# Two plain attentions of a macaron network: from a loop over sequences to a two-pass pipeline on 32-row tiles

### What does this kernel compute?

```python
def L0_attn(x, Wq, Wk, Wv, norm_w, Wo, bo, diff_weight):      # E = 128, H = 8, F = 8
    qs = (x @ Wq.T).reshape(b, s, 8, 2, 8)
    ks = (x @ Wk.T).reshape(b, s, 8, 2, 8)
    vs = (x @ Wv.T).reshape(b, s, 8, 16)
    scores = jnp.einsum('bqhif,bkhif->ibhqk', qs, ks) * 8 ** -0.5
    atts = softmax(scores, axis=-1)
    att = atts[0] - diff_weight * atts[1]
    o = jnp.einsum('bhqk,bkhe->bqhe', att, vs)
    rms = rsqrt(mean(o * o, axis=(-2, -1), keepdims=True) + eps)
    return ((o * rms * norm_w).reshape(b, s, 128) @ Wo.T + bo) * (1.0 - diff_weight)

def L1_attn(x, Wk, Wq, Wo, bo):                               # 16 heads of 8
    k, q, v = heads(x @ Wk), heads(x @ Wq), heads(x @ Wk)
    attn = softmax(einsum('bhqd,bhkd->bhqk', q, k) * 128 ** -0.5, axis=-1)
    return merge(einsum('bhqk,bhkd->bhqd', attn, v)) @ Wo + bo

x = x + L0_attn(layernorm(x), ...)      # after the first stack
x = x + L1_attn(layernorm(x), ...)      # after the first gated MLP
```

### What was edited?

Both attentions are unrolled over the sequences into a software pipeline; every engine's program is one list of pieces for a step `i`, in which several sequences are at different places. The four copies of q are gone: q and k of a sequence lie in 32-row groups, two heads of 8 features in each with a spare row, and a scores matmul uses the 32 rows of one group alone. q is kept twice, each copy with the other head's rows scaled to zero. A first pass gives the scores of sequence s+1 with queries on the partitions, from which VectorE takes the negated maxima. Those are transposed and added into the spare row of q (k holds 1 there). A second pass, of sequence s, gives the scores less their maximum with keys on the partitions, so that ScalarE's exponential can go straight into the values matmul. The row sums are made by GpSimd, which adds the two key halves, and a ones matmul; the division comes last, on the output of 256 columns. Values and sums use 32-column tiles, four positions in turn. In the differential attention the factor on the output is folded into the output weights.

```diff
+                def scores(s, k):
+                    v = k // 4
+                    c, h = v // 2, v % 2
+                    n = s + 1
+                    first, second = n < SEQS, s >= 0
...
+                        if 16 * n + k >= 2:
+                            pe.wait_ge(S["amax"], att(n, 16, k - 1))
...
+                        if 16 * s + k >= 2:
+                            pe.wait_ge(S["aexp"], att(s, 16, k - 1))
+                    for t in range(2):
+                        if first:
+                            r = slice(32 * S_ROW[k % 4], 32 * S_ROW[k % 4] + 32)
+                            a = pe.matmul(QB[k % 2][:, TOKENS * t:TOKENS * t + TOKENS], qz[r, n % 3, h, c, P * t:P * t + P], kp[r, n % 3, c, :],
+                                          start=True, stop=True, skip_group_check=True)
+                        if second:
+                            r = slice(32 * T_ROW[k % 4], 32 * T_ROW[k % 4] + 32)
+                            b = pe.matmul(TB[k % 2][:, TOKENS * t:TOKENS * t + TOKENS], kp[r, s % 3, c, P * t:P * t + P], qz[r, s % 3, h, c, :],
+                                          start=True, stop=True, skip_group_check=True)
...
+                def minima(s, v):
...
+                        last = pe.transpose(SB[1][:, P * t:P * t + P], nmz[:, v, t, :], ident[:, :])
...
+                def values(s, v):
...
+                    for kb in range(2):
+                        for g in range(4):
+                            u = 2 * g + v // 2 if kind == DIFF else 4 * g + v
+                            o = OB[0][32 * g:32 * g + 32, TOKENS * (v % 2):TOKENS * (v % 2) + TOKENS] if kind == DIFF else OB[s % 2][32 * g:32 * g + 32, 0:TOKENS]
+                            last = pe.matmul(o, vpad[s % 2][:, kb, u, :], PT[:, slot(v, g), TOKENS * kb:TOKENS * kb + TOKENS],
+                                             start=(v == 0 and kb == 0), stop=(v == WAVES - 1 and kb == 1), skip_group_check=True)
...
+                def totals(s, v):
...
+                        last = pe.matmul(o, onesv[:, v // 2 if kind == DIFF else v, :], PS[:, slot(v, g), :],
+                                         start=(kind == DIFF and v == 0), stop=(v == WAVES - 1), skip_group_check=True)
...
+                def take_q(s):
...
+                    for h in range(2):
+                        act.activation(qz[:, s % 3, h, :, :], SB[0][:, :].rearrange("p (t n) -> p t n", t=2), ACT.Identity,
+                                       scale=hv[:, 2 * kind + h:2 * kind + h + 1]).then_inc(S["aevq"], 1)
...
+                def exponential(s, k):
...
+                    act.activation(PT[:, k % 8, :], TB[k % 2][:, :], ACT.Exp).then_inc(S["aexp"], 1)
...
+                def half_sums(s, k):
...
+                    t = PT[:, k % 8, :].rearrange("p (a q) -> p a q", a=2)
+                    gp.tensor_tensor(PS[:, k % 8, :], t[:, 0, :], t[:, 1, :], ALU.add).then_inc(S["aps"], 1)
...
+                def maximum(s, k):
...
+                    c = 32 * S_ROW[k % 4] + 16 * (v % 2) + 8
+                    dve.tensor_reduce(nmz[:, v, :, c], QB[k % 2][:, :].rearrange("p (t k) -> p t k", t=2), AX.X, ALU.max, negate=True).then_inc(S["amax"], 1)
...
+                def lower(s, v):
+                    dve.wait_ge(S["anm"], att(s, 4, v + 1))
+                    t = qz[:, s % 3, v % 2, v // 2, :]
+                    dve.tensor_tensor(t, t, SB[1][:, 0:TOKENS], ALU.add).then_inc(S["aadd"], 1)
...
+                def invert(s, half=0):
...
+                        dve.reciprocal(sqd[:, 2, c], sqd[:, 1, c]).then_inc(S["arec"], 1)
...
+                        dve.reciprocal(orc, OB[s % 2][:, TOKENS:2 * TOKENS]).then_inc(S["arec"], 1)
...
+                for i in range(-3, SEQS + 3):
...
+                        if has(0) or has(-1):
+                            scores(i, 5)
+                        if has(0):
+                            values(i, 0)
+                        if has(2):
+                            if has(-2):
+                                pe.wait_ge(S["aevq"], att(i + 2, 2))
+                            elif has(2):
+                                pe.wait_ge(S["aon2"], i - 2 + 1)
+                            output(i - 2)
+                        if has(0) or has(-1):
+                            scores(i, 6)
+                        if has(0):
+                            totals(i, 0)
+                            minima(i, 3)
```

More of the change, by code:

```diff
@@ L61, in shape_constants, with halves @@
     return (np.ascontiguousarray(tabs, np.float32), np.ascontiguousarray(mask, np.float32),
-            np.eye(P, dtype=np.float32))
+            np.eye(P, dtype=np.float32), halves())
+def halves():
+    d = np.arange(P) % 32
+    low, high = (d < WIN // 2).astype(np.float64), (d >= WIN // 2).astype(np.float64)
+    scale = [8.0 ** -0.5, float(P) ** -0.5]
+    one = (d % (WIN // 2) == 8).astype(np.float64)
+    return np.ascontiguousarray(np.stack([low * scale[0], high * scale[0], low * scale[1], high * scale[1], one], 1), np.float32)
 def macaron(nc, x, w, cst, out):
@@ L222, in macaron, with att_count, att, slot @@
         DHS = [16, 8]
[L223 to L236, removed]
+        WAVES = 4
+        S_ROW, T_ROW = (0, 1, 2, 3), (2, 3, 0, 1)
+        ZEROED = 3
+        def att_count(kind):
+            def att(s, k=1, part=None):
+                return (kind * SEQS + s) * k + (k if part is None else part)
+            return att
+        def slot(v, g):
+            return (4 * v + T_ROW.index(g)) % 8
+        def seq_cols(t, s):
+            gq, jq = divmod(s, QUADS)
+            return t[:, gq, 1:1 + WINDOWS, jq * WIN:jq * WIN + WIN]
         nat = xs[:, :, :].rearrange("p b (t e) -> p (b t) e", e=P)
@@ L391, in _ @@
             gp.sem_inc(S["tab"], 4 * EARLY)
-            gp.sem_inc(S["a_rs"], 1)
             def attention(kind, N0, xb):
-                power(N0)
[L396 to L399, removed]
+                att = att_count(kind)
+                last = 2 * (kind + 1) * STEPS - 1
@@ new lines, in attention @@
+                gp.wait_ge(S["pv"], upto(last))
+                gp.wait_ge(S["rot3"], upto(last, 2))
+                gp.memset(vpad[0], 0.0)
+                gp.memset(xsf, 0.0)
+                gp.memset(rotf[:, 0:512], 0.0).then_inc(S["az"], 1)
+                gp.memset(onesv, 0.0).then_inc(S["az"], 1)
+                gp.wait_ge(S["az"], ZEROED * kind + 2)
+                d = 16 if kind == DIFF else 8
+                for k in range(32 // d):
+                    o = gp.memset(onesv[:, k, d * k:d * k + d], 1.0)
@@ new lines, in attention, with gather @@
+                o.then_inc(S["az"], 1)
+                power(N0)
+                gp.wait_ge(S["n_out"], (1 if kind == DIFF else 3) * BATCHES)
+                ycen = cen[:, :, :].rearrange("p (h g) (w c) -> p g h w c", g=GROUPS, w=4)
+                def gather(s):
+                    gq, jq = divmod(s, QUADS)
+                    if s >= 2:
+                        for n in ("apq", "apk", "apw"):
+                            gp.wait_ge(S[n], att(s - 2))
+                    gp.tensor_copy(ys[:, s % 2, :].rearrange("p (h w i) -> p h w i", h=2, i=WIN),
+                                   ycen[:, gq, :, :, jq * WIN:jq * WIN + WIN]).then_inc(S["ays"], 1)
@@ new lines, in has @@
+                def has(off):
+                    return 0 <= i - off < SEQS
+                for i in range(-3, SEQS + 3):
+                    if kind == DIFF:
+                        if has(0):
+                            half_sums(i, 13)
+                            half_sums(i, 14)
+                        if has(1):
+                            root(i - 1)
+                        if has(0):
+                            half_sums(i, 15)
+                        if has(-1):
+                            half_sums(i + 1, 0)
+                        if has(-3):
+                            gather(i + 3)
+                        if has(-1):
+                            half_sums(i + 1, 1)
+                            half_sums(i + 1, 2)
+                            half_sums(i + 1, 3)
+                            half_sums(i + 1, 4)
+                            half_sums(i + 1, 5)
+                            half_sums(i + 1, 6)
+                            half_sums(i + 1, 7)
+                            half_sums(i + 1, 8)
+                            half_sums(i + 1, 9)
+                            half_sums(i + 1, 10)
+                            half_sums(i + 1, 11)
+                            half_sums(i + 1, 12)
+                    else:
+                        if has(0):
+                            half_sums(i, 6)
+                            half_sums(i, 7)
+                            half_sums(i, 8)
+                            half_sums(i, 9)
+                        if has(-3):
+                            gather(i + 3)
+                        if has(0):
+                            half_sums(i, 10)
+                            half_sums(i, 11)
```

(240 more changed lines are left out.)

446 lines of the change are left out of this document (307 added, 139 removed).

### What does the profiler show before the change?

How to read it: one execution, slowest core, us unless ns; L and a number is a source line. 1 busy time by engine, 2 the same in 40 slices (tenths; PEclk the granted TensorE clock), 3 DMA queues, 4 the chain that set the end, 5 groups by cost and what they waited for, 6 DMA issues and landing times.

```text
span 4279.7 us, 169117 instructions
## 1 busy us (share of the span) xinstructions
PE 3987.9 (93%) x65073; PEld 2784.4 (65%) x65073; DVE 3378.8 (79%) x6465; ACT 2963.1 (69%) x6765; POOL 2335.9 (55%) x3577
## 2 busy tenths in 40 slices
PE   6999999999999996787789999999999999879998
PEld 3677777777777774555467777777777777645554
DVE  6888888888888885666578888888888888745554
ACT  4777777777777774455467777777777777626653
POOL 5777777777777772000267777777777777500000
PEclk9999999999999998999899999999999999979999
DMA  2111111111111110000011111112111121100000
GB/s 68 36 49 40 33 51 34 50 39 34 50 35 49 40 33 28 0 0 0 10 42 30 51 38 47 42 30 53 36 48 41 30 54 34 32 1 0 0 0 10
DMA packets 122195, 138.81 MB, mean 32 GB/s; under 512 B 44156, under 2 KB 66552, under 8 KB 121976
## 3 DMA queue, kind: packets, MB, share of 16 engines
q1 hardware_dynamic: 122104, 137.59, 12.6%
HBM read 35.76 MB, written 1.05 MB: 9 GB/s over the span
## 4 chain that ended last, share of the span: by engine, by line
PE 83%; issue 12%; DVE 2%; ACT 1%; POOL 1%; DVEq 0%; DMA 0%; ACTq 0%; POOLq 0%; SPq 0%
PE QB L545 24%; PE TB L551 17%; PE OB L616 8%; PE SB L590 6%; PE OB L605 6%; PE OB L640 6%; PE OB L659 3%; PE OB L751 3%; PE SB L762 2%; PE QB L740 1%; PE OB L635 1%; PE TB L740 1%; PE TB L623 1%; PE OB L629 1%; PE QB L725 0%
## 5 line engine op out<-in xcount | busy, mean ns | idle before, releaser
L407 POOL TENSOR_TENSOR t<-t 128x512 f32<-128x512 f32 x768 | 979.2, 1276 | 504.1 <-DVE t L1154 504.1
L545 PE MATMUL QB<-wqkv,xst 128*128 128x512 f32 x2304 | 1182.6, 610 | 28.7 <-DVE t L1154 17.9
L431 POOL TENSOR_TENSOR t<-t,rn 128x1024 f32<-128x1024 f32 x384 | 738.7, 1924 | 30.0
L901 ACT ACTIVATE sq<-QB 128x512 f32<-128x512 f32 x768 | 444.5, 592 | 222.1 <-PE QB L545 168.9
L1151 DVE TENSOR_TENSOR t<-QB,rot 128x512 f32<-128x512 f32 x768 | 513.5, 669 | 33.9 <-ACT sq L901 33.3
L1154 DVE TENSOR_TENSOR t<-QB,rot 128x512 f32<-128x512 f32 x768 | 522.1, 680 | 7.9 <-POOL t L407 7.8
L1162 DVE TENSOR_REDUCE ss<-sq 128x8 f32<-128x512 f32 x768 | 511.2, 676 | 2.8
L545 PEld LDWEIGHTS QB<-wqkv,xst 128*128 128x128 f32 x2304 | 386.4, 191 | 182.6 <-issue 106.9
L551 PE MATMUL TB<-ident,t 128*128 128x128 f32 x3072 | 415.4, 278 | 4.5 <-POOL t L431 2.9
L551 PEld LDWEIGHTS TB<-ident,t 128*128 128x128 f32 x3072 | 334.6, 141 | 111.4 <-issue 84.0
L929 ACT ACTIVATE pT<-TB 128x512 f32<-128x512 f32 x384 | 208.6, 595 | 233.2 <-PE TB L551 233.2
(11 more groups left out here) (187 smaller groups left out, 7493.7 us busy)
## 6 DMA issues: line engine op xcount, KB each, us to landing
vj<-xs SPq DMA_DIRECT2D x1536, 64.0 KB, 2.0
wqkv<-L_ffn_Wqkv SPq DMA_DIRECT2D x36, 512.0 KB, 3.6
wo<-L_ffn_Wo SPq DMA_DIRECT2D x12, 512.0 KB, 4.2
w<-L_ffn_W SPq DMA_DIRECT2D x12, 341.0 KB, 3.0
w<-L_ffn_W SPq DMA_DIRECT2D x12, 128.0 KB
xs<-L_attn_x SPq DMA_DIRECT2D x8, 128.0 KB, 3.7
tabs<-rotary SPq DMA_DIRECT2D x1, 1024.0 KB, 7.1
out<-xs SPq DMA_DIRECT2D x8, 128.0 KB, 2.5
```

What stands on the lines that cost most here:

```text
L407: gp.tensor_tensor(t1[:, g, c, :], t1[:, g, c, :], t2[:, c % 2, :], ALU.add).then_inc(S[f"add{c}"], 1)
L431: gp.tensor_tensor(t, t, r1.unsqueeze(2).to_broadcast([P, 16, DH]), ALU.mult).then_inc(S["kn" if k else "qn"], 1)
L545: pe.matmul(QB[c % 2][:, :], xst[:, g, :], wqkv[:, BATCH * c:BATCH * c + BATCH], start=True, stop=True).then_inc(S[f"qk{c}"], 1)
L901: act.activation(sq[:, c % 2, :], QB[c % 2][:, :], ACT.Square).then_inc(S[f"sq{c}"], 1)
```

### How fast was the old version?

| what | us |
|---|---|
| median of 3 runs | 4278.81 |
| lowest, highest | 4278.05, 4278.88 |
| the profiled execution, its own time | 4281.46 |
| its span in the profile | 4279.7 |
| TensorE busy in the span | 3987.9 (93%) |
| VectorE | 3378.8 (79%) |
| ScalarE | 2963.1 (69%) |
| GpSimd | 2335.9 (55%) |

### Did it help?

The kernel now needs 5.8% less time.

The changed kernel takes 4028.49 us (median of 4 runs, 4020.58 to 4036.98), the kernel before 4278.43 us beside it: a ratio of 0.9418, 95% interval 0.9391 to 0.9445, 250 us less. Forecast were 3930 us and a saving of 350 us. The direction was right and the time lies in the range, 1.5 us inside its upper bound.

The account below looks back on a forecast made before the run. Bound by TensorE and VectorE together with their handshakes: nine passes of about 22 and 20 us plus 8 us to fill and drain give 206 and 188 us instead of 362 and 382, 350 us less, 3930 us; range 3850 to 4030.

Parts of the forecast that it names:

- What bounds the new step: In both attention loops, TensorE and VectorE together with their handshakes were to bound a step of about 22 and 20 us.
- That 32-row tiles overlap: In both attentions' scores, matmuls on 32-row tiles were to run two at once, 128 x 0.25 / 2 us a sequence.
- the stack's 64x32 tiles: Evidence for overlap from the stack: 24,576 matmuls of 226 ns fill only 287 us, so 12 ns each.
- The strongest case for a slower kernel: Both attention loops: 32-row tiles writing 128 columns run in series, nine passes of 61 us, 4630 us; chance of slower 0.04.
- The step: One step of the attention pipelines: about 22 us in the first attention and 20 us in the second.
- overlap across steps: TensorE's 22 us of scores, values and sums, less for this overlap, plus 3 us of projections and transposes: about 22 us.
- Filling and draining: Ends of each attention pipeline: nine passes for eight sequences, and 8 us to fill and drain.

### Why was the prediction right in direction and range, and where its size was off?

**Main cause.** The kernel is 250 us faster (4278.4 to 4028.5 us) because TensorE now does a sequence in 26.8 us in the first attention and 22.85 us in the second, at the full clock, where a sequence took 45 and 48 us before. Eight such steps of each save 347 us, and filling and draining the pipeline give 118 us of that back. TensorE's work in the second attention shows where a step got shorter. The values, formerly one tile after the other, took 16.6 us a sequence and now take 6.3 us with their sums, four column tiles at once. The transposes of probabilities took 10.4 us; those of the maxima, in their place, take 1.6 us. The scores took 16.2 us and take 11.7 us, although there are twice as many of them: a first pass for the maxima of the next sequence and a second pass for the scores less their maxima run at the same time on different row groups.

The change pays only with that last overlap. With both passes put on the same row group the kernel took 4620.5 us, slower than before the change, and a step 74.3 and 68.4 us. With the sequences run one after the other it took 4693.4 us, 78.2 and 68.5 us each. But both runs lost the clock along with the overlap: it was 0.50 and 0.52 in them. With TensorE busy throughout, the steps on one row group would be 37 and 34 us at the full clock (an estimate, half of the measured), which would keep about half of what a step gained. So the overlap of the passes with the clock that it had, and the smaller work of values and transposes, carry the gain together, and no run separates the three. That VectorE's and ScalarE's work in the two loops fell from 450 and 417 us to 257 and 193 does not set the new step: both engines now wait for TensorE.

**What bounds the new step: half right.** The prediction named TensorE and VectorE with their handshakes together; it is TensorE alone, busy for 26.07 of 26.80 us and 22.72 of 22.85 us. With VectorE's maxima cut from 0.68 to 0.42 us each, 4 us a step, the steps kept their length to within 0.07 us.

**That 32-row tiles overlap: right, and read from the right rows.** It was argued from the stack's 64x32 tiles. In the trace the two passes' halves (a float32 matmul is two halves there) start 10 ns apart. Two at once were forecast for the scores; where two score sets follow each other directly, it is four, 16 halves in 1.19 us against 8 in 1.07 us. The strongest case for a slower kernel was that they do not overlap, priced at 4630 us; with the passes forced onto one row group the kernel came out at 4620.5 us. The price agrees by chance in part, since it was reckoned at full clock with no overlap anywhere, and the run had overlap in values and sums and half the clock.

**The step: mis-sized by 61 us in all.** Predicted were 22 and 20 us, measured 26.8 and 22.85; eight steps of each make 38 + 23 us. The scores took 13.9 us of the first attention's step (16 reckoned), values and sums 6.3 us (6 reckoned), but projections, transposes and the tail 6.6 us where 3 were allowed, 0.7 us of them a wait. And the prediction took 25 us of TensorE's work down to 22 for overlap across steps, while the pieces measured from start to start fill the whole 26.8 us. Pieces of different tile shape alternate, and next to a change of shape the spacing of two halves is 0.31 or 0.32 us instead of 0.21. About 30 changes a step at 0.1 us would be 3 us, an estimate; no run took them out. The Trainium skill states in TensorEngine Tiling (Array Packing), Tiling Modes, Key Properties, that changing the tiling mode drains the engine; the spacings agree with it, though they do not show what the time goes to.

**Filling and draining: mis-sized by 60 us.** The prediction allowed the time of a ninth step and 8 us, 30 and 28 us in all. Measured are 293.2 - 8 x 26.8 = 79 us and 221.9 - 8 x 22.85 = 39 us. The step of the prediction that failed is that the ends were priced at the steady state's rate. The granted clock is 0.57 in the first 72 us of the first loop, 0.55 in its last 81 us and 0.56 in the first 43 us of the second, against 1.00 between. The same four halves of a projection take 2.08 us there and 1.13 us in the middle. With idle row groups given matmuls of constant data, so that two passes were always issued, the two loops fell from 515.1 to 473.6 us and the kernel to 3999.8 us, 29 us less, for more work. So the clock is part of the 60 us. What lowers it stays open. Only one score pass is there at the very start and end, but the clock was also 0.50 with both passes in the array (1754.9 to about 1784 us and 1931 to 1951 us of the first loop), and 1.00 with one alone at the end of the second loop (3946.9 to about 3965 us). The rest of the 60 us was not separated either: a last chain of values, division, norm and output has no other sequence to hide behind, which is argued and was not tested.

**A small term not forecast.** Outside the loops the profiled span lost another 15 us, about as much as the changed kernel's runs differ among themselves (16 us). 9 of them lie between the last update of X and the first gather of the second attention, 25.2 us before and 16.0 after: VectorE's three memsets there (5.3 us) are now GpSimd's, done earlier. The other 6 were not followed.

The sum: 394 us of loops forecast, 61 us for the steps and 60 for the ends make the 515 measured; the loops took 744 us before, 744 - 515 is 229, and 15 outside make 244 us between the profiled spans. That the time still lies in the range is in part luck: it is 1.5 us inside the upper bound of 4030 us, and two of the four runs, at 4036.4 and 4037.0 us, lie above it.

### What carries over to other kernels?

When small matmuls share the array on row groups, price the steady state and the two ends apart: the ends ran at little over half the clock here and cost twice what the steady rate says. What runs beside a matmul can matter more than the matmul itself: putting two passes on the same row group multiplied their time by 3.7, a factor of about two from the lost overlap and about two from the clock. And put pieces of the same tile shape next to each other: two score sets in a row took 1.1 to 1.6 us here, two apart 2.1 us, and the attention with more sets in such pairs spent 11.7 us on its scores and not 13.9. A kernel with all of them paired was not tried.

### What did the runs show of the hardware that was not expected?

- A recorded busy time of 100% need not go with the full clock. With both passes on one row group TensorE was busy for 74.12 of 74.33 us at 0.50; in the changed kernel's steady step it was busy for 26.07 of 26.80 us at 1.00.
- The clock did not come back at once when both passes did. In the first attention the first step with both, from 1754.9 to 1791.3 us by its gathers, took 36.3 us, against 26.8 later. Nor did the clock hold because both were there: it was 0.50 from about 1931 to 1951 us with both, and 1.00 from 3946.9 to about 3965 us with one.
- A reciprocal of 128x256 on VectorE took 1739 ns, as against 421 ns for a multiplication of that size. The Trainium skill says in VectorE: DVE Perf Modes, section First, the fixed hardware budget, that a reciprocal is an iterative divide with a repeat count of 8; the trace shows a factor of four between the whole instructions.
